# Attention inside a two-layer kernel: the second causal mask moves from TensorE to GpSimd, and half of one mask matmul of the first is cut

## The chip, the core and the metric

The kernel runs on one core of a Trainium2 chip. The metric is device time in microseconds (us) of one execution, the median of several. Engines are named as in the profile: PE is TensorE (PEld its weight loads), DVE is VectorE, ACT is ScalarE, POOL is GpSimd, SP is SyncE, which only issues transfers here. L757 means line 757 of the kernel before. PSUM is the memory that TensorE writes its results to; SBUF is the large on-chip memory.

## The reference, cut to what matters

The program is two transformer-like layers over 32 sequences of 256 tokens with 128 features: attention, a mixture of experts, a state-space layer and a quantised feed-forward layer. Only the attention changes:

```python
q, k, v = (split_heads(q), split_heads(k), split_heads(v))      # 16 heads of 8
scores = jnp.einsum('bhqd,bhkd->bhqk', q, k)
causal = jnp.tril(jnp.ones((Tx, Tx), dtype=bool))               # 256 x 256
scores = jnp.where(causal[None, None], scores, -jnp.inf) / np.sqrt(HEAD_SIZE)
attn = jax.nn.softmax(scores, axis=-1)
out = jnp.einsum('bhqk,bhkd->bhqd', attn, v)
out = out.transpose(0, 2, 1, 3).reshape(Bx, Tx, Ex)
return out @ Wo.T + bo
```

## The kernel before

The stages run one after the other: set-up, `attention_inputs` (normalisation and projections), `attention`, `experts`, `state_space`, `fp4_ffn`. Each engine has its own program, executed in the order in which it is written, and waits on semaphores for the others.

`attention` works in 64 steps. Step n = 2b + f handles eight of the sixteen heads of sequence b (f = 0 or 1). Each score is computed twice. The first time it is laid out with queries on the partitions (`scores`, three units u = 0, 1, 2), and only to find each query's maximum: DVE reduces each unit (`maxima`, L915), splits the negated maxima into three bf16 parts by four small operations (`split_max`, L920 to L923), PE turns them (`turn_max`, L766) and DVE copies them out of PSUM (L927). The second time it is laid out with keys on the partitions (`scores_t`, three units): TensorE adds the negated maximum (the `selm` matmul of L751) to the product of keys and queries, and ACT takes the exponential into `prob0` and `prob1` in SBUF (L876). `values` (L782) then multiplies these with the values.

Both layouts need the causal mask. Before the change both get it on TensorE: a matmul of an identity (`identd`) with a table of 0 and -1e30 (`maskqd` at L731, `maskkd` at L757) is added onto the diagonal blocks in PSUM. Keys and queries use 64 of the 128 rows of the array, so two heads (`par` = 0, 1) pass side by side, and each mask is made of two 64-row halves (`a` = 0, 1): four matmuls for each unit.

The order within a step is written out by hand. In step n PE executes

```python
scores(n + 1, nf, nslot, 0); scores_t(n, f, s, 0); by_query(n - 2, f)
scores(n + 1, nf, nslot, 1); scores_t(n, f, s, 1); (turn_back, project)[f](b - 2, s)
scores(n + 1, nf, nslot, 2); scores_t(n, f, s, 2); values(n - 1, ...); turn_max(n + 1, nf)
```

so the values belong to the step before, and the maxima to the step after. `by_query` (L790) turns the output of step n - 2 back to queries on partitions; DVE normalises it (`normalise`, L932 and L934); `turn_back` (L796, in steps with f = 0) and `project` (L801, f = 1) carry out the output projection of sequence b - 2. DVE's order in a step is maxima 0, normalise, maxima 1, in steps with f = 1 `gate` (L939), maxima 2, the four operations of `split_max`, `turn_max`, and after a step with f = 1 `residual` (L945), which adds the gated output to `xT`, both operands in SBUF. It therefore stands at the beginning of the next step with f = 0. The first `maxima` of that step is queued behind it.

POOL has almost nothing to do in this stage: it copies one sequence's values into `vst` (`take_v`, L688) every second step. ACT takes six exponentials a step, copies the output of `values` (L860) and, with f = 0, the turned output (L864). SP issues the loads of keys and queries, two steps' use ahead, each released by `st_ready`.

Of the kernel before, what the change touches and what calls it, by code (L numbers as in the profile page):

```python
# [17 lines left out]
BF16 = mybir.dt.bfloat16  # L18
# [8 lines left out]
P = 128  # L27
# [23 lines left out]
def bc(ap, shape):  # L51
    return ap.to_broadcast(shape)
# [41 lines left out]
def setup(nc, k, d):  # L94

    ctx = k.ctx
    sem = lambda n: ctx.enter_context(nc.semaphore(n))
# [6 lines left out]
    def load(name, shape, src, t=F32, when=SOON, own=None):  # L104
        tile = (own or sb)(name, shape, t)
        if src is not None:
            when.append((tile[:], src))
        return tile
# [9 lines left out]
    k.sin0 = load("sin0", [P, T], d["c_sin0"])  # L118
    k.cos1 = load("cos1", [P, T], d["c_cos1"], when=LATE)
    k.sin1 = load("sin1", [P, T], d["c_sin1"], when=LATE)  # L120
    halves = {n: load(n, [P, 2, P], None, BF16) for n in ("identd", "maskqd", "maskkd")}
    k.identd, k.maskqd, k.maskkd = (halves[n] for n in ("identd", "maskqd", "maskkd"))
    for n, src in (("identd", "c_identb"), ("maskqd", "c_maskq"), ("maskkd", "c_maskk")):
        for r in range(2):
            SOON.append((halves[n][64 * r:64 * r + 64, :, :], d[src].rearrange("(a p) f -> p a f", a=2)))

# [42 lines left out]
    with lctx:  # L169
# [15 lines left out]
        rows = lsb("s_rows", [NB, 2 * E])  # L185
# [3 lines left out]
        silu_done, mod_ready, steps = sem("silu_c_done"), sem("mod_ready"), sem("setup_steps")  # L189
# [408 lines left out]
def attention(nc, k):  # L598
# [9 lines left out]
    with ctx:  # L608
        sem = lambda n: k.ctx.enter_context(nc.semaphore("a2_" + n))
        sb = lambda n, s, t=F32: ctx.enter_context(nc.sbuf_tensor("a2_" + n, s, t))  # L610
        pb = lambda n, banks=1: ctx.enter_context(nc.psum_tensor("a2_" + n, [P, banks * 512], F32))
        K = HD * NTERM
# [23 lines left out]
        ps_mT = [ps_s[pair_of(f, 2)][:, 0:T // 2].bitcast(BF16) for f in range(2)]  # L636
        stacks = [[sem(f"stacks{f}{s}") for s in range(2)] for f in range(2)]
        (s_ready, max_done, st_ready, exp_done, pv_done, mparts_ready, mT_ready, mT_done, v_done, oT_done, o_ready,
         attn_ready, aT_ready, aT_done, wo_ready, wo_done, zeros, steps) = (sem(n) for n in (
             "s max st exp pv mparts mT mTdone vdone oTdone o attn aT aTdone wo wodone zeros steps").split())  # L640
        nload = 16 * 2 * (1 + len(TERMS))
        block = ctx.enter_context(nc.Block())

# [41 lines left out]
        @block.gpsimd  # L685
        def _(pool):
            def take_v(b, s):
                nc.gpsimd.tensor_copy(vst[s][:, :, :, 0:HD].rearrange("p j h d -> p (j h) d"),  # L688
                                      k.v[:, ds(b * T, T)].rearrange("p (h d) -> p h d", d=HD)).then_inc(v_done, 1)

            for s in range(2):
                nc.gpsimd.memset(vst[s][:, :, :, HD + 1:], 0.0)
                nc.gpsimd.memset(vst[s][:, :, :, HD:HD + 1], 1.0)
                take_v(s, s)
            with pool.Fori(0, NB // 2 - 1) as i:
                for s in range(2):

                    pool.wait_ge(pv_done, 4 * i + 2 * (s + 1))
                    take_v(2 * i + 2 + s, s)

        @block.tensor
        def _(pe):
# [5 lines left out]
            def scores(n, f, s, u):  # L708

                pe.wait_ge(max_done, UNITS * n + u + 1)  # L710
                heads = by_head(f, s)
                pair = ps_s[pair_of(f, u)]
                banks = [pair[:, 0:512], pair[:, 512:1024]]
                if u == 0:
                    for i in range(PI):
                        for par in range(2):
                            q, kk = heads[i][par]
                            nc.tensor.matmul(banks[par][:, i * P:(i + 1) * P], q[:, 0:P], kk[:, 0:P],
                                             start=(i == 0), stop=False, skip_group_check=True)
                    masked = [b.rearrange("p (i t) -> p i t", t=P) for b in banks]  # L720
                else:
                    for i in range(2):
                        for par in range(2):
                            q, kk = heads[2 * (u - 1) + i][par]
                            nc.tensor.matmul(banks[par][:, i * T:(i + 1) * T], q[:, P:T], kk[:, 0:T],
                                             start=(i == 0), stop=False, skip_group_check=True)
                    masked = [b.rearrange("p (i t) -> p i t", t=T)[:, :, P:T] for b in banks]
                for a in range(2):
                    for par in range(2):
                        rows = slice(K * par, K * (par + 1))  # L730
                        last = nc.tensor.matmul(masked[par], k.identd[rows, a, :],  # L731
                                                bc(k.maskqd[rows, a, :].unsqueeze(1), [K, masked[par].shape[1], P]),
                                                start=False, stop=(a == 1), skip_group_check=True)
                last.then_inc(s_ready, 1)

            def scores_t(n, f, s, u):

                pe.wait_ge(exp_done, 6 * n + 2 * u + 2)
                heads = by_head(f, s)
                banks = [ps_t[(2 * u + par) % 3][:] for par in range(2)]  # L740
                at, count = (0, T) if u < 2 else (P, P)
                each = 512 // count
                for i in range(each):
                    g = 2 * u + i if u < 2 else i
                    for w in range(2):
                        for par in range(2):
                            q, kk = heads[g][par]
                            rows = slice(K * par, K * (par + 1))
                            left, right = ((k.selm[rows, g * P:(g + 1) * P], mT[f][rows, at:T]),
                                           (kk[:, at:at + P], q[:, at:T]))[w]  # L750
                            nc.tensor.matmul(banks[par][:, i * count:(i + 1) * count], left, right,  # L751
                                             start=(i == 0 and w == 0), stop=False, skip_group_check=True)
                masked = [b.rearrange("p (i t) -> p i t", t=count)[:, :, 0:P] for b in banks]
                for a in range(2):
                    for par in range(2):
                        rows = slice(K * par, K * (par + 1))
                        last = nc.tensor.matmul(masked[par], k.identd[rows, a, :],  # L757
                                                bc(k.maskkd[rows, a, :].unsqueeze(1), [K, each, P]),
                                                start=False, stop=(a == 1), skip_group_check=True)
                        if a == 1:  # L760
                            last.then_inc(st_ready, 1)

            def turn_max(n, f):
                pe.wait_ge(mparts_ready, n + 1)
# [4 lines left out]
            def values(n, f, b, s):  # L769

                if f == 0:
                    pe.wait_ge(v_done, b + 1)
                pe.wait_ge(exp_done, 6 * n + 9)
                pe.wait_ge(oT_done, n + 1)
                for g in range(2):
                    for j in range(2):
                        for x in range(QH):
                            h = QH * g + x
                            v = vst[s][:, j, HALF * f + h, :]
                            out = ps_oT[VW * x:VW * (x + 1), g * T + j * P:(g + 1) * T]  # L780
                            pt = (prob0, prob1)[j][f][:, h, :]
                            last = nc.tensor.matmul(out, v, pt, start=(j == 0), stop=(j == 1))  # L782
                last.then_inc(pv_done, 1)
# [119 lines left out]
        def _(dve):  # L903
# [38 lines left out]
            def residual(b):  # L942
                dve.wait_ge(wo_done, b + 1)
                x = k.xT[:, ds(b * T, T)]
                nc.vector.tensor_tensor(x, x, gated[:], ALU.add)  # L945
# [12 lines left out]
            def body(b, s, first=False, last=False):  # L958
                ch.start(b + 1)
                for f in range(2):  # L960
                    n = 2 * b + f
                    ahead = not (last and f == 1)
                    nf = 1 - f
                    if ahead:
                        maxima(n + 1, nf, 0)
                    if not first:
                        normalise(n - 2, f, 1 - s, ch.link)
                    if ahead:
                        maxima(n + 1, nf, 1)
                    if f == 1 and old(b):  # L970
                        gate(b - 2)
                    if ahead:
                        maxima(n + 1, nf, 2)
                        split_max(n + 1, ch.link)
                        turn_max(n + 1, nf)
                    if f == 1 and old(b):
                        residual(b - 2)
                ch.close()

            def epilogue():  # L980
# [1220 lines left out]
```

## Time and profile before

| | us |
|---|---|
| median of three runs | 2278.39 (2277.47 to 2279.73) |
| profiled execution | 2280.38 |
| its span, first to last instruction | 2278.1 |
| outside the span | 2.3 |
| steps of the attention, first to last `turn_max` | 203.7 to 635.7 |

The profiled execution lies 2.0 us above the median of the runs. The span is what the trace shows; differences are worked out in it and carried over to the median. In a row of the timeline the first number is the start in us from the beginning of the span and the second the duration; x4 means that four like instructions were merged; the bracket gives the idle time of the engine ahead of the row and what ended it.

### The profile page before, as it was taken

What the parts mean: (1) busy time and instruction counts of PE and PEld (TensorE: products, weight loads), DVE (VectorE), ACT (ScalarE), POOL (GpSimd) and SP (SyncE); (2) the same over time, 40 slices, a digit from 0 to 9 for tenths busy, and PEclk for the clock granted to TensorE, in tenths of its full rate; (3) what the DMA queues carried; (4) which work ended last, traced back from release to release, by engine and by line L of the source; (5) the groups of instructions that cost most, each with busy time, mean ns of one, the idle gap of its engine ahead of it and who ended that gap; (6) DMA issues with size and microseconds to landing.
All of it is one profiled execution on the core that took longest, in us unless ns stands there. A gap on an engine that the chain in (4) does not pass through costs nothing. (4 is left out here: it accounts for less than half of the span.)

```text
span 2278.1 us, 44178 instructions
## 1 busy us (share of the span) xinstructions
PE 1941.2 (85%) x13907; PEld 1356.6 (60%) x13907; DVE 1726.9 (76%) x3616; ACT 1225.8 (54%) x2385; POOL 661.4 (29%) x524
## 2 busy tenths in 40 slices
PE   3775999999959999999999988999989895565565
PEld 2443666666637777777777766666666663333343
DVE  5664888888857777877877855878888885788886
ACT  1442555555547667667667644565655553433442
POOL 0331000000014554554554541121121211344443
PEclk9997999999969999999999998999999997788887
DMA  6564222222200000000000000000000000010100
GB/s 213 158 178 130 80 76 78 77 74 78 70 1 1 1 1 0 0 0 0 0 0 0 1 1 0 0 0 0 0 0 0 0 0 14 33 41 32 41 37 23
DMA packets 113074, 82.00 MB, mean 36 GB/s; under 512 B 14248, under 2 KB 105632, under 8 KB 112384
## 3 DMA queue, kind: packets, MB, share of 16 engines
q1 hardware_dynamic: 109144, 75.09, 11.2%
q10 hardware_dynamic: 3880, 6.28, 0.8%
q8 instruction: 27, 0.44, 0.1%
q14 instruction: 23, 0.19, 0.0%
HBM read 49.83 MB, written 27.30 MB: 34 GB/s over the span
## 5 line engine op out<-in xcount | busy, mean ns | idle before, releaser
L1147 POOL TENSOR_TENSOR b_hidlow<-b_hid,b_hidhigh 128x512 fp32r<-128x512 f32 x272 | 351.3, 1292 | 334.2 <-ACT b_hidhigh L1190 334.2
L876 ACT ACTIVATE a_prob<-a_t 128x512 f32<-128x512 f32 x384 | 208.4, 595 | 171.7 <-PE a_t L757 171.7
L915 DVE TENSOR_REDUCE a_negmax<-a_s 128x4 f32<-128x1024 f32 (+1 forms) x192 | 234.5, 1223 | 44.7 <-PE a_s L731 42.6
L1210 ACT ACTIVATE b_act_g<-b_g 128x512 f32<-128x512 f32 x272 | 162.4, 597 | 166.9 <-PE b_c L1103 164.0
L1321 DVE TENSOR_TENSOR b_gu<-b_act_g,b_u 128x512 f32<-128x512 f32 x256 | 174.6, 682 | 90.4 <-ACT b_act_g L1210 90.3
L1190 ACT CAST b_hidhigh<-b_hid 128x512 fp32r<-128x512 f32 x272 | 167.7, 617 | 44.9 <-DVE b_hid L1330 43.9
L1330 DVE TENSOR_TENSOR b_hid<-b_gu,b_c 128x512 f32<-128x512 f32 x256 | 174.3, 681 | 4.2
L1114 PE MATMUL b_out<-b_hidhigh,b_wdhigh 128*128 128x512 f32 x272 | 154.2, 567 | 1.4 <-POOL b_hidlow L1147 1.4
L1679 POOL TENSOR_TENSOR c_adtu<-upto,c_adt 128x512 f32<-128x512 f32 x64 | 64.7, 1043 | 260.0 <-DVE c_adt L1758 260.0
L688 POOL COPY a_vst<-v 128x256 f32 (+1 forms) x32 | 12.9, 402 | 416.8 <-PE a_oT L782 416.8
L1514 PE MATMUL c_p<-wconv,c_hpad 128*128 128x256 f32 x512 | 122.5, 389 | 0.0
L1098 PE MATMUL b_g<-b_hlow,b_wghigh 128*128 128x512 f32 x272 | 118.0, 434 | 0.0
L1514 PEld LDWEIGHTS c_p<-wconv,c_hpad 128*128 128x128 f32 x512 | 97.4, 195 | 20.0 <-issue 8.3
L1114 PE MATMUL b_out<-b_hidhigh,b_wdlow 128*128 128x512 f32 x272 | 107.3, 395 | 0.0
L1114 PE MATMUL b_out<-b_hidlow,b_wdhigh 128*128 128x512 f32 x272 | 107.1, 394 | 0.0
L1098 PE MATMUL b_g<-b_hhigh,b_wghigh 128*128 128x512 f32 x272 | 106.6, 392 | 0.0
L1098 PE MATMUL b_u<-b_hhigh,b_wuhigh 128*128 128x512 f32 x272 | 106.4, 391 | 0.0
L1098 PE MATMUL b_u<-b_hlow,b_wuhigh 128*128 128x512 f32 x272 | 106.4, 391 | 0.0
L1098 PE MATMUL b_g<-b_hhigh,b_wglow 128*128 128x512 f32 x272 | 106.4, 391 | 0.0
L1098 PE MATMUL b_u<-b_hhigh,b_wulow 128*128 128x512 f32 x272 | 106.1, 390 | 0.0
L751 PE MATMUL a_t<-a_mT,selm 64*128 64x256 bf16 (+1 forms) x1024 | 99.1, 244 | 1.6 <-ACT a_prob L876 1.2
L1103 PE MATMUL b_c<-b_cT,sele 96*128 96x512 bf16 x256 | 100.0, 390 | 0.0
(338 smaller groups left out, 4938.6 us busy)
## 6 DMA issues: line engine op xcount, KB each, us to landing
parts_q<-a_partq SPq DMA_DIRECT2D x128, 128.0 KB, 2.3
a_qst<-parts_q SPq DMA_DIRECT2D x128, 128.0 KB
a_kst<-parts_k SPq DMA_DIRECT2D x256, 48.0 KB
parts_k<-a_partk SPq DMA_DIRECT2D x48, 128.0 KB, 2.4
a_kst<-parts_k SPq DMA_DIRECT2D x128, 32.0 KB
d_xg<-xT SPq DMA_DIRECT2D x16, 256.0 KB, 2.3
d_mod<-modrows SPq DMA_DIRECT2D x16, 256.0 KB, 3.3
out<-xT SPq DMA_DIRECT2D x16, 256.0 KB, 2.0
```

The lines of the kernel that those rows point to most:

```text
L751: nc.tensor.matmul(banks[par][:, i * count:(i + 1) * count], left, right, start=(i == 0 and w == 0), stop=False, skip_group_check=True)
L876: nc.scalar.activation(out, src, ACT.Exp, scale=float(HD) ** -0.5).then_inc(exp_done, 1)
L915: nc.vector.tensor_reduce(out, src, X, ALU.max, negate=True).then_inc(max_done, 1)
L1098: last = nc.tensor.matmul(ps[(p + s) % 2][:], wp[:, w], hp[:], start=(j == 0), stop=(j == 2))
L1103: last = nc.tensor.matmul(ps_c[(p + s) % 2][:], k.sele[:, w], cT[s][:], start=True, stop=True)
L1114: last = nc.tensor.matmul(ps_out[:], wp[:, w], hp[:, slot, :], start=(p == 0 and j == 0), stop=(p == NP - 1 and j == 2))
L1147: nc.gpsimd.tensor_tensor(hidp[1][:, slot, :], hid[:, (p + s) % 2, :], hidp[0][:, slot, :].bitcast(F32), ALU.subtract).then_inc(hlow_done, 1)
L1190: nc.scalar.copy(hidp[0][:, slot_of(s, p), :], hid[:, (p + s) % 2, :]).then_inc(hhigh_done, 1)
L1210: nc.scalar.activation(act_g[:, (p + s) % 2, :], ps_g[(p + s) % 2][:], ACT.Silu).then_inc(silu_done, 1)
L1321: nc.vector.tensor_tensor(gu[:, (p + s) % 2, :], act_g[:, (p + s) % 2, :], ps_u[(p + s) % 2][:], ALU.mult).then_inc(gu_done, 1)
L1330: nc.vector.tensor_tensor(hid[:, (p + s) % 2, :], a, b, ALU.mult).then_inc(hid_done, 1)
L1514: last = nc.tensor.matmul(ps_x[t // 2][:, (t % 2) * DIN:(t % 2 + 1) * DIN], window(t, j), k.wconv[:, j, 0:DIN], start=(j == 0), stop=(j == ...
```

## The change

The transposed scores are no longer masked in PSUM. The four `maskkd` matmuls of each unit of `scores_t` are gone, with the `maskkd` table and its two loads in the set-up, and the last `selm` and key-query matmuls signal ACT instead. After all six exponentials of a step are written, POOL sets the entries above the diagonal to zero in place in SBUF with three affine selects, one for each unit: two over four heads (128 x 512 elements) and one over eight (128 x 1024). POOL waits for the split of the next step's maxima (`mparts_ready`) and for the exponentials; `values` on PE now waits for the selects (`causal_done`) instead of the exponentials. In the first layout the second half of each mask (`a` = 1, rows 64 to 127) covers only columns 64 to 127, the others being zero there: 64 columns for each head instead of 128.

```diff
-    halves = {n: load(n, [P, 2, P], None, BF16) for n in ("identd", "maskqd", "maskkd")}
+    halves = {n: load(n, [P, 2, P], None, BF16) for n in ("identd", "maskqd")}
...
+            zero = pool.to_reg(0.0)
...
+            def causal(n, f):
+
+                pool.wait_ge(mparts_ready, n + 2)
+                pool.wait_ge(exp_done, 6 * n + 9)
+                pool.sem_inc(seen, 1)
+                for u in range(UNITS):
+                    diagonal = prob0[f][:, QH * u:QH * (u + 1), 0:P] if u < 2 else prob1[f][:]
+                    nc.gpsimd.affine_select(diagonal, diagonal, [[0, diagonal.shape[1]], [1, P]], ALU.is_ge, zero,
+                                            base=0, channel_multiplier=-1).then_inc(causal_done, 1)
+
+            causal(0, 0)
+            causal(1, 1)
+            causal(2, 0)
+            causal(3, 1)
             with pool.Fori(0, NB // 2 - 1) as i:
                 for s in range(2):
 
                     pool.wait_ge(pv_done, 4 * i + 2 * (s + 1))
                     take_v(2 * i + 2 + s, s)
+                    for f in range(2):
+                        causal(4 * i + 4 + 2 * s + f, f)
...
-                        last = nc.tensor.matmul(masked[par], k.identd[rows, a, :],
-                                                bc(k.maskqd[rows, a, :].unsqueeze(1), [K, masked[par].shape[1], P]),
+                        above = P // 2 * a
+                        last = nc.tensor.matmul(masked[par][:, :, above:P], k.identd[rows, a, :],
+                                                bc(k.maskqd[rows, a, above:P].unsqueeze(1),
+                                                   [K, masked[par].shape[1], P - above]),
                                                 start=False, stop=(a == 1), skip_group_check=True)
...
-                            nc.tensor.matmul(banks[par][:, i * count:(i + 1) * count], left, right,
-                                             start=(i == 0 and w == 0), stop=False, skip_group_check=True)
-                masked = [b.rearrange("p (i t) -> p i t", t=count)[:, :, 0:P] for b in banks]
-                for a in range(2):
-                    for par in range(2):
-                        rows = slice(K * par, K * (par + 1))
-                        last = nc.tensor.matmul(masked[par], k.identd[rows, a, :],
-                                                bc(k.maskkd[rows, a, :].unsqueeze(1), [K, each, P]),
-                                                start=False, stop=(a == 1), skip_group_check=True)
-                        if a == 1:
-                            last.then_inc(st_ready, 1)
+                            last = nc.tensor.matmul(banks[par][:, i * count:(i + 1) * count], left, right,
+                                                    start=(i == 0 and w == 0), stop=(w == 1), skip_group_check=True)
+                            if i == each - 1 and w == 1:
+                                last.then_inc(st_ready, 1)
...
-                pe.wait_ge(exp_done, 6 * n + 9)
+                pe.wait_ge(causal_done, UNITS * (n + 1))
...
+                if last:
+                    dve.sem_inc(mparts_ready, 1)
```

## Rows read from the trace of the kernel before

**Rows 1.** The page, part 1: busy time, share of the span, instructions.
```profile
PE 1941.2 (85%) x13907; PEld 1356.6 (60%) x13907; DVE 1726.9 (76%) x3616; ACT 1225.8 (54%) x2385; POOL 661.4 (29%) x524
```

**Rows 2.** Busy time by windows: the input stage, then the attention's steady part.
```profile
core 0: us, PE busy (x) PEld busy (x) DVE busy (x) ACT busy (x) POOL busy (x), PEclk, DMA share, GB/s
60.00:180.00 120.00, 88.93 (x396) 53.00 (x394) 80.14 (x133) 55.06 (x126) 40.08 (x30) 0.97 0.65 174
240.00:620.00 380.00, 376.47 (x6206) 246.10 (x6206) 309.08 (x611) 220.47 (x417) 10.87 (x27) 1.00 0.27 77
```

**Rows 3.** Lines L766 and L757 alone: durations, first and last start, forms.
```profile
L766 PE MATMUL a_s<-identb,a_mparts x128: 219/229/314, 203.7 to 635.7; 128*128 128x128 bf16 x128
...
L757 PE MATMUL a_t<-maskkd,identd x768: 269/269/418, 206.2 to 640.1; 64*128 64x256 bf16 x128, 64*128 64x512 bf16 x64
```

**Rows 4.** Who waited for whom, 240 to 620 us: total, times, longest.
```profile
DVE a_negmax L915 <- PE a_s L731: 29.3, 70, 0.5
...
PEld a_s L766 <- DVE a_mparts L923: 10.9, 55, 0.2
...
DVE a_gated L939 <- PE a_oT L801: 4.7, 28, 0.2
```

**Rows 5.** Timeline of one step with f = 0.
```profile
299.92 0.28 PE L766 MATMUL a_s<-identb,a_mparts 128*128 128x128 bf16 x2
...
300.37 0.59 PE L731 MATMUL a_s<-maskqd,identd 64*128 64x512 bf16 x4
...
300.45 0.41 DVE L945 TENSOR_TENSOR xT<-xT,a_gated 128x256 f32 x1
...
301.01 1.22 DVE L915 TENSOR_REDUCE a_negmax<-a_s 128x8 f32<-128x1024 f32 x1
...
301.13 0.21 PEld L757 LDWEIGHTS a_t<-maskkd,identd 64*128 64x128 bf16 x4
...
302.54 0.29 DVE L934 TENSOR_TENSOR a_attn<-a_oT,a_rden 128x128 f32<-128x128 f32 x1
...
302.80 1.23 DVE L915 TENSOR_REDUCE a_negmax<-a_s 128x4 f32<-128x1024 f32 x1
...
303.34 0.44 PE L796 MATMUL a_oT<-ident,a_attn 128*128 128x128 f32 x2
...
303.94 0.38 PE L731 MATMUL a_s<-maskqd,identd 64*128 64x256 bf16 x4
...
304.36 1.22 DVE L915 TENSOR_REDUCE a_negmax<-a_s 128x4 f32<-128x1024 f32 x1 [0.34 <-PE a_s L731]
...
304.41 0.38 ACT L864 COPY a_attnT<-a_oT 128x256 f32<-128x256 f32 x1
...
305.13 1.51 PE L782 MATMUL a_oT<-a_prob,a_vst 128*32 128x256 f32 x32
...
306.25 0.18 DVE L923 TENSOR_TENSOR a_mparts<-a_mrest,a_mparts 128x16 bf16<-128x16 f32 x1
```

**Rows 6.** Timeline of the following step, with f = 1.
```profile
306.57 0.28 PE L766 MATMUL a_s<-identb,a_mparts 128*128 128x128 bf16 x2
...
310.84 0.55 DVE L939 TENSOR_SCALAR a_gated<-a_oT,bo,mod 128x256 f32<-128x256 f32 x1 [0.17 <-PE a_oT L801]
...
313.48 0.23 PE L766 MATMUL a_s<-identb,a_mparts 128*128 128x128 bf16 x1
```

**Rows 7.** POOL's groups by form: busy us, mean ns, idle before.
```profile
L1147 POOL TENSOR_TENSOR b_hidlow<-b_hid,b_hidhigh 128x512 fp32r<-128x512 f32 x272 | 351.3, 1292 | 334.2 <-ACT b_hidhigh L1190 334.2
...
L1682 POOL TENSOR_TENSOR c_skip<-c_xs,dwide 128x1024 f32<-128x1024 f32 x16 | 37.7, 2357 | 177.5 <-ACT c_xs L1642 177.5
...
L688 POOL COPY a_vst<-v 128x256 f32 x30 | 12.1, 403 | 416.8 <-PE a_oT L782 416.8
...
L692 POOL MEMSET a_vst<- 128x736 f32 x2 | 1.4, 712 | 10.2 <-POOLq L440 10.2
```

**Rows 8.** Timeline of POOL at the beginning of the experts stage.
```profile
665.65 3.16 POOL L1140 TENSOR_TENSOR b_wulow<-wu,b_wuhigh 128x1408 fp32r<-128x1408 f32 x1
668.78 3.60 POOL L1140 TENSOR_TENSOR b_wdlow<-wd,b_wdhigh 128x1408 fp32r<-128x1408 f32 x1
```

**Rows 9.** Timeline of DVE in the same stretch.
```profile
658.71 0.68 DVE L1349 TENSOR_TENSOR b_wdlow<-wd,b_wdhigh 128x512 fp32r<-128x512 f32 x1
...
667.85 1.52 DVE L1234 TENSOR_TENSOR b_hlow<-b_hT,b_hhigh 128x512 fp32r<-128x512 f32 x1 [1.62 <-ACT b_hhigh L1184]
```

More of the change, by code:

```diff
@@ L120, in setup @@
     k.sin1 = load("sin1", [P, T], d["c_sin1"], when=LATE)
-    halves = {n: load(n, [P, 2, P], None, BF16) for n in ("identd", "maskqd", "maskkd")}
-    k.identd, k.maskqd, k.maskkd = (halves[n] for n in ("identd", "maskqd", "maskkd"))
-    for n, src in (("identd", "c_identb"), ("maskqd", "c_maskq"), ("maskkd", "c_maskk")):
+    halves = {n: load(n, [P, 2, P], None, BF16) for n in ("identd", "maskqd")}
+    k.identd, k.maskqd = halves["identd"], halves["maskqd"]
+    for n, src in (("identd", "c_identb"), ("maskqd", "c_maskq")):
         for r in range(2):
@@ L638, in attention @@
         (s_ready, max_done, st_ready, exp_done, pv_done, mparts_ready, mT_ready, mT_done, v_done, oT_done, o_ready,
-         attn_ready, aT_ready, aT_done, wo_ready, wo_done, zeros, steps) = (sem(n) for n in (
-             "s max st exp pv mparts mT mTdone vdone oTdone o attn aT aTdone wo wodone zeros steps").split())
+         attn_ready, aT_ready, aT_done, wo_ready, wo_done, causal_done, seen, steps) = (sem(n) for n in (
+             "s max st exp pv mparts mT mTdone vdone oTdone o attn aT aTdone wo wodone causal seen steps").split())
         nload = 16 * 2 * (1 + len(TERMS))
```

## The prediction, written before the changed kernel was run

> **What bounds the kernel now.** I read the page first: PE is the busiest engine of the whole program, and POOL the idlest of the four [rows 1]. That is a mean over stages, so I next took busy time by windows. In the steady part of the attention PE shows 376.47 of 380 us and POOL 10.87 [rows 2]. PE looks like the bound, but the rows of a busy PE overlap; who waits for whom says more. DVE waits for PE's first masks (29.3 us in 70 waits), and PE waits for DVE at the end of each of 55 steps (10.9 us) [rows 4]. So neither engine alone sets the pace: a chain does that runs through DVE and visits PE.
>
> The timeline of a step with f = 0 shows it. I count from the start of `turn_max`, 299.92. The first maxima start at 1.09, when the masks of their unit end (300.37 + 0.59, then 0.05). From there to the end of the second maxima (304.03) is 3.02. Then DVE stands 0.34, until the masks of unit 2 end (303.94 + 0.38 = 304.32). The third maxima take 1.22, the split ends at 306.43 (0.85 later), and the next `turn_max` starts 0.14 after that: 1.09 + 3.02 + 0.34 + 1.22 + 0.85 + 0.14 = 6.66, against 306.57 - 299.92 = 6.65 [rows 5, 6]. In the step with f = 1 (6.91) the wait is 0.17, of `gate` for `project`, and `gate` itself fills DVE [rows 6]. First to last `turn_max`, the 63 periods are 432.0 us, 6.86 each [rows 3].
>
> **What the masks on PE are worth.** Four mask matmuls with 256 columns pass in 0.21 us (two side by side) [rows 5]; four with 512 columns therefore in 0.42. Removed in a step: 0.21 + 0.21 + 0.42 = 0.84 us of PE, twelve matmuls (768 / 64) [rows 3]. The halved `a` = 1 matmuls save half of a pair: 0.105 in unit 0, 0.05 in units 1 and 2, 0.21 together. PE loses 1.05 us of work a step. The chain gets less:
>
> - First maxima: their masks are 0.11 shorter, so they start at 0.98 instead of 1.09. Every step gains 0.11.
> - f = 0: ahead of the last masks of unit 2 PE loses 0.11 + 0.21 + 0.05 + 0.21 + 0.05 = 0.63. One new wait comes up: `turn_back` needs DVE's normalise, ready at 2.91 before, now 2.80, plus about 0.1 to be seen; PE would be there at 3.42 - 0.58 = 2.84 [rows 5], so 0.06 to 0.1 is given back. The masks end at 4.40 - 0.63 + 0.08 = 3.85. The second maxima end at 4.11 - 0.11 = 4.00. The wait of 0.34 is gone, with 0.15 to spare. Gain 0.11 + 0.33 = 0.44.
> - f = 1: the same shift brings `project` forward by more than the 0.17 that `gate` waits [rows 6]. Gain 0.11 + 0.15 = 0.26; DVE is then nearly solid.
>
> 32 x 0.44 + 31 x 0.26 = 22.1 us. The rest of PE's 1.05 is hidden: it becomes idle time ahead of `turn_max`. The two loads less in the set-up I cost at nothing; they are 2 x 32 KB beside the MBs of weights there, and a gain of a few tenths of a us is the other bound. The loads of the attention are released earlier, at a DMA share of 0.27 [rows 2], so nothing there is late.
>
> **What the selects cost POOL.** The trace has no affine select. Bounds for 512 elements: writing alone, 712 ns for 736, hence about 0.5 us; a subtraction of two tensors 1.29 us; for 1024 elements 0.9 and 2.36 us [rows 7]. So the three selects cost between 1.9 and 4.9 us. The nearest row is the copy, one input and one output: 0.403 us for 256 [rows 7]. In proportion: 0.80 + 0.80 + 1.61 = 3.2 us a step. I take that; it also leaves something for the comparison, as the fixed part of the copy is counted twice and four times.
>
> A price from a page: the Trainium skill, GPSIMD Engine Reference, "Elementwise — side-by-side cycle accounting", has a tight loop at 769 ns for 512 elements; by it the sum would be 0.77 + 0.77 + 1.54 = 3.1 us, an estimate, and the forecast would hardly move. No run here shows it.
>
> Is there room? POOL may start when the split ends, about the start of `turn_max` (the exponentials of the step end before that). It must be done when `values` is to start. Before, that was at 5.21 [rows 5]; with 1.05 less work on PE it would be 4.2, but with f = 0 `values` also waits for ACT's copy of the turned output, which ran from 4.49 to 4.87 [rows 5] and will end at about 4.4, so 4.5; with f = 1 for `gate`, about 4.7. `values` takes 1.44 to the next `turn_max` (306.57 - 305.13), so a select ending up to 6.21 - 1.44 = 4.8 (f = 0) or 5.2 (f = 1) delays nothing. 3.2 is hidden with 1.2 to spare; without that cover each 0.1 beyond costs up to 6 us in all. `take_v` stands behind the selects of every second step and adds 0.4 there, needed a step later.
>
> **Where the selects meet DVE.** POOL and DVE can block each other. While a POOL subtraction ran from 665.65 to 668.81, DVE's subtraction of two SBUF tensors started at 667.85, took 1.52 instead of 0.68, and ended at 669.37, 0.56 after POOL; POOL's next one, queued right behind without a wait, took 3.60 instead of 3.16 [rows 8, 9]. So DVE waited for the running POOL instruction to end and got in ahead of the next. The Trainium skill, SBUF — State Buffer, "Who interferes with whom", gives the rule: a DVE instruction with two SBUF inputs and a GpSimd instruction that reads SBUF exclude each other for a whole instruction, and a reduction never takes part; the trace agrees on the first by the 1.52 us.
>
> In the attention one DVE instruction of that kind falls into the time of the selects: `residual`, at 0.53 to 0.94 in every step with f = 0 [rows 5], behind which the first maxima are queued. (The split's small operations have such operands too, but run at 5.3 to 6.1, when POOL is done.) The first select runs from about 0.0 to 0.80. `residual` then ends 0.29 after it (0.41, less the 0.12 by which 0.56 is under 0.68), at 1.09, and the maxima start at about 1.11 instead of 0.98. That costs 0.13 in 30 steps, 3.9 us. Bounds: nothing with a select of 0.5 us, 0.62 x 30 = 19 us with one of 1.29.
>
> The clock stays: granted 0.97 in a stretch where PE was busy 74% [rows 2], and PE will be about 5.5 of 6.5 us.
>
> **Sum.** 22.1 - 3.9 = 18.2 us off 2280.4 gives 2262.2 for the profiled execution; it stood 2.0 above the median, so 2260 measured.
>
> **Rivals** (times on the scale of the median).
> 1. The select is dear. At the price of the two-tensor rows (1.29; 4.9 together) `residual` eats 19 us and `values` is just late: some 2276, no change. It turns at a first select of about 1.4 us (22.1 = 30 x (1.4 + 0.32 - 0.98)). Beyond, `values` waits for POOL: at 1.5 us and 5.7 in all, two steps take 6.7 (to the split, with the late maxima) + 5.7 + 1.8 = 14.2, 7.1 each against 6.86, 15 us slower: 2293. For it: a select compares and chooses beside reading and writing. Against: it reads one tensor, and the rows with one operand are far cheaper. The same section of the GPSIMD Engine Reference of the Trainium skill speaks for it: branching on data costs about 12 cycles an element there, an estimate of 5 us for each 512; no run here shows it.
> 2. POOL keeps DVE out over all three selects. Then `residual` ends at 3.2 + 0.29, the maxima start 2.5 late in 30 steps: 2260 + 2.4 x 30 = about 2332. Against it: DVE got in between two such POOL instructions [rows 8, 9], though once. The Trainium skill, GPSIMD Engine Reference, "Instruction dispatch", warns that a core begins the next Pool instruction as soon as its own share is done; by that rule the hand-over could fail.
> 3. The relief does not reach DVE: another wait of PE (`turn_back` for normalise, `scores_t` for the exponentials, within 0.1 us of each other now) takes the place of the 0.34. Then only 0.11 x 63 - 3.9 = 3 us are won: 2275.
>
> **Chances.** Forecast 0.65, with its own range 2254 to 2271 (selects of 0.5 to 1.1 us); rival 1 0.22, of which about half ends slower; rival 2 0.05; rival 3 0.08. A measurement here tells 0.2%, 4.6 us, from no change. Faster: 0.65 and a little of rival 1, 0.69. Same: rival 3 and the middle of rival 1, 0.14. Slower: 0.17. The range 2254 to 2283 leaves out some 0.04 below and 0.15 above.
>
> **What would show it.** Right: no L757, POOL's three selects of 0.8, 0.8 and 1.6 us from the start of `turn_max`; periods of about 6.35 and 6.65; `residual` stretched to about 0.55 with f = 0; no waits of maxima 2 and `gate` for PE; PE waiting 0.3 or more for the split. Wrong: `values` waiting for POOL (rival 1), `residual` of 3 us (rival 2), maxima 2 still waiting for PE (rival 3), or a clock below 0.95 in the attention.

## The result, and the profile after

| | before | after |
|---|---|---|
| median, us | 2277.93 (four runs) | 2237.96 (2233.24 to 2238.90, four runs) |
| span of the profiled execution, us | 2278.1 | 2236.0 |
| first to last `turn_max`, us | 432.0 | 390.8 |
| step with f = 0 / f = 1, us | 6.65 / 6.91 | 5.96 / 6.30 |

The ratio is 0.9821, with a 95% interval of 0.9804 to 0.9838: 40 us faster. The prediction said 18 and a range down to 2254, so the sign was right and the size was not: the gain is more than twice as large and the time lies below the range. Of the 42.1 us in the span, 41.2 are in the 63 steps. (Every second step with f = 0 is 0.3 to 0.4 longer, before and after: the steps are written as a loop over two sequences, and these are the ones where it starts over. The table and the rows show the others.)

The windows of the steady part after the change, with the columns as in [rows 2]:

```profile
core 0: us, PE busy (x) PEld busy (x) DVE busy (x) ACT busy (x) POOL busy (x), PEclk, DMA share, GB/s
240.00:580.00 340.00, 316.84 (x5474) 212.87 (x5468) 295.26 (x603) 216.35 (x412) 137.31 (x191) 1.00 0.29 84
```

PE was busy 99% and is now at 93%, DVE went from 81% to 87%, POOL from 3% to 40%. The granted clock is still 1.00. First and last `turn_max` (L779 now), answering to [rows 3]:

```profile
L779 PE MATMUL a_s<-identb,a_mparts x128: 219/229/314, 201.3 to 592.1; 128*128 128x128 bf16 x128
```

POOL's groups by form, the new ones beside the copy of [rows 7]:

```profile
L704 POOL TENSOR_SCALAR_AFFINE_SELECT a_prob<-a_prob 128x512 f32<-128x512 f32 x128 | 83.5, 676 | 247.0 <-DVE a_mparts L936 244.2 <-ACT a_prob L889 2.8
L704 POOL TENSOR_SCALAR_AFFINE_SELECT a_prob<-a_prob 128x1024 f32<-128x1024 f32 x64 | 69.7, 1089 | 0.0
...
L688 POOL COPY a_vst<-v 128x256 f32 x30 | 11.8, 392 | 0.0
```

A select costs 0.68 us for 512 elements on the mean and 1.09 for 1024. The timeline of one step with f = 0 answers to [rows 5]; DVE and POOL (three selects merged in one row), then PE:

```profile
312.81 0.29 DVE L940 COPY a_mT<-a_s 128x256 bf16<-128x256 bf16 x1 [0.38 <-PE a_s L779]
313.01 0.58 DVE L958 TENSOR_TENSOR xT<-xT,a_gated 128x256 f32 x1
313.52 1.21 DVE L928 TENSOR_REDUCE a_negmax<-a_s 128x8 f32<-128x1024 f32 x1
314.66 0.24 DVE L945 RECIPROCAL a_rden<-a_oT 128x16 f32<-128x16 f32 x1
314.93 0.29 DVE L947 TENSOR_TENSOR a_attn<-a_oT,a_rden 128x128 f32<-128x128 f32 x1
315.14 2.36 DVE L928 TENSOR_REDUCE a_negmax<-a_s 128x4 f32<-128x1024 f32 x2
...
318.16 0.18 DVE L936 TENSOR_TENSOR a_mparts<-a_mrest,a_mparts 128x16 bf16<-128x16 f32 x1
```

```profile
312.69 2.45 POOL L704 TENSOR_SCALAR_AFFINE_SELECT a_prob<-a_prob 128x512 f32<-128x512 f32 x3 [4.08 <-DVE a_mparts L936]
```

```profile
312.48 0.29 PE L779 MATMUL a_s<-identb,a_mparts 128*128 128x128 bf16 x2 [0.25 <-DVE a_mparts L936]
...
317.00 1.51 PE L795 MATMUL a_oT<-a_prob,a_vst 128*32 128x256 f32 x32 [0.32 <-ACT a_attnT L877]
318.44 0.29 PE L779 MATMUL a_s<-identb,a_mparts 128*128 128x128 bf16 x2
```

Two things are to be seen. DVE works from 312.81 to 318.34 with hardly a gap, and those of its instructions that need nothing from the one ahead start up to 0.08 before its row ends (313.52 + 1.21 = 314.73, but L945 starts at 314.66). Before the change the same instruction started 0.02 after the end of the one ahead. And `turn_max` starts 1.44 after `values` does (318.44 - 317.00), which waited for ACT's copy. The step ahead of it, with f = 1, DVE and PE, answers to [rows 6]:

```profile
307.16 1.23 DVE L928 TENSOR_REDUCE a_negmax<-a_s 128x8 f32<-128x1024 f32 x1 [0.37 <-PE a_s L750]
308.30 0.25 DVE L945 RECIPROCAL a_rden<-a_oT 128x16 f32<-128x16 f32 x1
...
309.92 0.53 DVE L952 TENSOR_SCALAR a_gated<-a_oT,bo,mod 128x256 f32<-128x256 f32 x1
310.38 1.21 DVE L928 TENSOR_REDUCE a_negmax<-a_s 128x4 f32<-128x1024 f32 x1
...
312.25 0.17 DVE L936 TENSOR_TENSOR a_mparts<-a_mrest,a_mparts 128x16 bf16<-128x16 f32 x1
```

```profile
310.73 1.51 PE L795 MATMUL a_oT<-a_prob,a_vst 128*32 128x256 f32 x32
...
312.48 0.29 PE L779 MATMUL a_s<-identb,a_mparts 128*128 128x128 bf16 x2 [0.25 <-DVE a_mparts L936]
```

Here `turn_max` comes 1.75 after `values` and 0.06 after the end of the split (312.42): it waits for DVE. Before the change it came 1.44 after `values` and 0.14 after the split with f = 0 (306.57 - 305.13, 306.57 - 306.43) [rows 5, 6], and the same with f = 1, whose rows, with the `turn_max` at 313.48 [rows 6], give 1.44 and 0.13:

```profile
312.04 1.51 PE L782 MATMUL a_oT<-a_prob,a_vst 128*32 128x256 f32 x32
...
313.17 0.18 DVE L923 TENSOR_TENSOR a_mparts<-a_mrest,a_mparts 128x16 bf16<-128x16 f32 x1
```

In the 53 steps of the steady part before the change the first distance is 1.44 or 1.45, the second 0.11 to 0.15. The prediction overlooked this sign: `turn_max` did not wait for the split then, it stood behind `values` in PE's own queue.

### The profile page after: what moved, and what is told of

It is laid out like the page before. It is cut to its first block and busy times, and to the rows that moved or that the text cites. A ratio compares the mean times of both kernels' runs of the same rounds, so it can differ in the third digit from the quotient of the medians.

```text
span 2236.0 us, 42977 instructions
## 1 busy us (share of the span) xinstructions
PE 1897.8 (85%) x13139; PEld 1329.6 (59%) x13139; DVE 1715.8 (77%) x3616; ACT 1224.8 (55%) x2385; POOL 809.3 (36%) x716
## 5 line engine op out<-in xcount | busy, mean ns | idle before, releaser
L704 POOL TENSOR_SCALAR_AFFINE_SELECT a_prob<-a_prob 128x512 f32<-128x512 f32 (+1 forms) x192 | 150.3, 814 | 247.0 <-DVE a_mparts L936 244.2
L795 PE MATMUL a_oT<-a_prob,a_vst 128*32 128x256 f32 (+1 forms) x2048 | 96.5, 328 | 11.0 <-ACT a_attnT L877 9.0
L315 POOL TENSOR_TENSOR d_htt<-d_htt,d_hex 128x704 f32<-128x704 f32 x32 | 53.6, 1674 | 144.4 <-DVE d_htt L308 144.4
```

The lines of the kernel that those rows point to most:

```text
L315: link(nc.gpsimd.tensor_tensor(tt, tt, ex, ALU.subtract))
L704: nc.gpsimd.affine_select(diagonal, diagonal, [[0, diagonal.shape[1]], [1, P]], ALU.is_ge, zero, base=0, channel_multiplier=-1).then_inc(c ...
```

## The experiments

Two theories were set against each other. Theory 1 is the prediction's: a chain through DVE set the step, and PE's relief counts only where DVE's listed waits are. Theory 2 is formed from the rows above: PE's queue set the step, from one end to the other, and DVE followed with waits for PE too short to be listed; the change made PE short enough for DVE (f = 1) and ACT's copy ahead of `values` (f = 0) to take over. Every kernel was timed against the kernel before on the same chip, whose median was 2279.83 for the first four and 2280.56 for the others. "Steps" is the time from the first to the last `turn_max`.

| kernel | median, us | ratio (95%) | steps, us | f = 0 / f = 1 |
|---|---|---|---|---|
| before | | 1 | 432.0 | 6.65 / 6.91 |
| the change | 2237.96 | 0.9821 (0.9804 to 0.9838) | 390.8 | 5.96 / 6.30 |
| `e1_half_only` | 2267.56 | 0.9945 (0.9928 to 0.9961) | 419.4 | 6.44 / 6.69 |
| `e8_selects_only` | 2279.26 | 0.9999 (0.9990 to 1.0009) | 431.3 | 6.65 / 6.91 |
| `e6_act_gate_before` | 2278.69 | 0.9996 (0.9987 to 1.0006) | 431.5 | 6.65 / 6.91 |
| `e3_no_selects` | 2241.72 | 0.9831 (0.9815 to 0.9848) | 391.9 | 5.97 / 6.31 |
| `e7_act_gate_after` | 2230.53 | 0.9777 (0.9761 to 0.9793) | 386.9 | 5.96 / 6.17 |
| `e2_no_half` | 2248.19 | 0.9855 (0.9839 to 0.9872) | 399.8 | 6.12 / 6.42 |
| `e4_double_selects` | 2253.36 | 0.9878 (0.9861 to 0.9894) | 405.2 | 6.58 / 6.31 |
| `e5_no_split_wait` | 2269.78 | 0.9948 (0.9931 to 0.9965) | 423.0 | 6.33 / 7.04 |

**The halved mask alone (e1).** The kernel before, with `above = P // 2 * a` and the shorter column ranges of L731 as in the change, and nothing else.

> The kernel before with one part of the change alone: the a = 1 mask matmuls of the first layout cover 64 columns a head instead of 128; both masks stay on TensorE. PE loses 0.21 us a step (0.105 + 0.05 + 0.05). Theory 1, as the prediction had it (a chain through DVE sets the step, PE is only visited): the first maxima start 0.11 earlier, the rest is hidden, 0.11 x 63 = 7 us, about 2271. Theory 2 (PE's own queue set the step before the change: turn_max starts 1.44 us after values in both kinds of step, DVE follows with waits too short to be listed): all of it counts, 0.21 x 63 = 13 us, about 2265.

0.9945 is 12.5 us, and the step falls by 0.21 with f = 0 and 0.22 with f = 1: every column taken from PE counts in full. The 0.11 that was expected of theory 1 is refuted, but it is less than the prediction's own bullets give. By them the listed wait of 0.34 hands on all of the 0.21 with f = 0, and `project` comes 0.155 earlier with f = 1: 32 x 0.21 + 31 x 0.155 = 11.5 us. The time cannot tell that from 13. The step with f = 1 can, as it fell by 0.22 and not by 0.155. Its end:

```profile
307.31 1.51 PE L784 MATMUL a_oT<-a_prob,a_vst 128*32 128x256 f32 x32
...
308.50 0.18 DVE L925 TENSOR_TENSOR a_mparts<-a_mrest,a_mparts 128x16 bf16<-128x16 f32 x1
308.75 0.29 PE L768 MATMUL a_s<-identb,a_mparts 128*128 128x128 bf16 x2
```

`turn_max` still comes 1.44 after `values`, but only 0.07 after the split instead of 0.13. DVE gained the 0.155 of the bullets, PE gained 0.06 more, and the step went with PE.

**The selects alone (e8).** The kernel before with the `causal` functions of the change on POOL and `pe.wait_ge(causal_done, ...)` ahead of `values`; `maskkd` stays.

> The kernel before with the other addition alone: both masks stay on TensorE, and the three affine selects of each step run on POOL as well (they zero what is zero already), with values waiting for them as in the change. Theory 1: DVE sets the step, so residual, stretched to about 0.59 by the first select in steps with f = 0, delays the first maxima by 0.03 to 0.1 in 30 steps: 1 to 3 us slower. Theory 2: PE sets the step and DVE has the room: within 1 us of the kernel before.

No difference: POOL's 2.3 us a step and the stretched `residual` are free. The run does not tell the theories apart, though. Its interval is 2 us wide to each side, where theory 1 gave 1 to 3 us, and `residual`, at 0.51, ends 0.05 before the first maxima start, which is at 1.09 after `turn_max` as before:

```profile
298.91 0.51 DVE L963 TENSOR_TENSOR xT<-xT,a_gated 128x256 f32 x1
299.47 1.23 DVE L933 TENSOR_REDUCE a_negmax<-a_s 128x8 f32<-128x1024 f32 x1
```

**`gate` on ACT, in the kernel before (e6).**

```diff
-                nc.vector.tensor_scalar(gated[:], ps_wo, k.bo[:], k.mod[:, 0, 2, ds(b, 1)], ALU.add, ALU.mult
-                                        ).then_inc(wo_done, 1)
+                nc.scalar.activation(gated[:], ps_wo, ACT.Identity, bias=gbo[:, ds(b, 1)],
+                                     scale=k.mod[:, 0, 2, ds(b, 1)]).then_inc(wo_done, 1)
```

> The kernel before with gate moved from DVE to ACT (one activation with scale and bias, gate times bias made once). It takes 0.46 us of work and the listed wait of 0.17 from DVE in every step with f = 1. Theory 1: that chain gets 0.63 shorter in 30 steps, 19 us, about 2259. Theory 2: PE sets the step, nothing is won: 2276 to 2279.

No difference, and the waits of DVE show where the time went (the step with f = 1; `gate` would stand between the two):

```profile
309.30 1.23 DVE L925 TENSOR_REDUCE a_negmax<-a_s 128x4 f32<-128x1024 f32 x1
311.13 1.22 DVE L925 TENSOR_REDUCE a_negmax<-a_s 128x4 f32<-128x1024 f32 x1 [0.60 <-PE a_s L733]
```

The 0.63 taken from DVE came back as a wait of 0.60 for PE: the third maxima start 4.71 after `turn_max` (at 306.42 in this run) and started at 4.73 before, because the masks of their unit end then. `gate` was not on the path that set the step. The 19 us of theory 1 had left this wait out; with it, the prediction's chain too would have gained only 0.02 in each of 30 steps. So this run shows that DVE's work was free at this place, and not which engine held `turn_max`: that rests on the step of e1 with f = 1 and on the 1.44 in every step.

**The change without the selects (e3).** The calls of `causal` are out, and `values` waits for `exp_done`; the transposed scores stay unmasked.

> The changed kernel without the affine selects; values waits for the exponentials again. The transposed scores are then not masked at all, so this leaves out a part of the computation. It prices the relief of PE without what POOL adds. Theory 1: the selects cost what the prediction gave them, 3.9 us, so 2234. Theory 2: the steps with f = 0 are set by the copy of the turned output ahead of values, and residual ends in time for all but some 15 of them: within 1 us of the changed kernel, 2237 to 2238.

0.9831 against 0.9821, the intervals overlapping, and steps that agree within 0.01: the selects cost nothing that can be measured.

**`gate` on ACT, in the changed kernel (e7).** The edit of e6.

> The changed kernel with gate moved from DVE to ACT, the same edit that moved nothing in the kernel before. Theory 2 (the bound has passed from PE to DVE in the steps with f = 1, where DVE now works without a gap from its first maxima to the split): these steps fall from 6.30 to about 5.96, where values, 1.44 before turn_max and released by ACT, sets them; steps with f = 0 stay. 0.34 x 30 = 10 us: a ratio of about 0.978 to the kernel before. If PE still set the step: 0.982, as the change itself.

The edit that did nothing before now wins: the ratio is 0.9777, and this kernel beats both others. The steps themselves give less than expected, 3.9 us and not 10: f = 1 falls to 6.17 and not to 5.96. The third maxima now wait 0.22 for PE, and the split still ends 0.06 or 0.07 before `turn_max` in all of these steps. In every second one, as here, ACT's activation of 0.57 also holds `values` until 1.44 before `turn_max`:

```profile
310.74 1.22 DVE L938 TENSOR_REDUCE a_negmax<-a_s 128x4 f32<-128x1024 f32 x1 [0.22 <-PE a_s L752]
...
312.62 0.17 DVE L946 TENSOR_TENSOR a_mparts<-a_mrest,a_mparts 128x16 bf16<-128x16 f32 x1
```

```profile
311.42 1.51 PE L797 MATMUL a_oT<-a_prob,a_vst 128*32 128x256 f32 x32 [0.28 <-ACT a_gated L884]
312.86 0.28 PE L781 MATMUL a_s<-identb,a_mparts 128*128 128x128 bf16 x2
```

So the 0.978 that was expected was met by luck: some 6 of the 10 us lie outside the steps and are not explained. The time outside the steps differs between the profiled executions by up to 5 us (1841.9 here, 1845.2 in the change, 1847.1 in e3).

**The change without the halved mask (e2).** L731 as before, full width.

> The changed kernel with the a = 1 matmuls of the first mask full again: only the move of the second mask is left. Theory 2: with PE relieved, DVE sets the steps and only the first unit's 0.105 reaches it (the first maxima at 1.09 instead of 0.98): 0.11 x 31 in steps with f = 1, and at most that with f = 0, where the copy of the turned output sets values: 3.4 to 7 us slower than the changed kernel, ratio 0.9836 to 0.9851. If PE still set the step, 13 us, 0.988.

0.9855: 7.7 us slower than the change by the ratios, a little above what theory 2 gave (9.0 in the steps; with f = 0 the later exponentials push ACT's copy and with it `values` by 0.16). In the steps, the same halving was worth 12.6 us in e1. The times alone could not tell these two apart; by the steps, its worth depends on what else PE carries.

**The selects twice (e4).** A second triple like the first, behind a wait for it.

> The changed kernel with the three selects of each step carried out twice, one triple after the other. POOL needs about 4.7 us a step instead of 2.3 to 2.5. By the prediction's deadline (done by 4.8 after turn_max with f = 0, 5.2 with f = 1) they end at 5.0 and 4.8: 0.2 x 30, 6 us slower than the changed kernel. Theory 2 has values at 4.52 with f = 0 and PE without any room there: turn_max 0.2 to 0.6 later in 30 steps, 12 us slower, ratio 0.987; with f = 1 nothing. If the selects had room for any price: no change.

0.9878, 13 us slower than the change, as theory 2 had it. In both kinds of step `values` waits for POOL; with f = 1 (the first two rows) `turn_max` still comes later than 1.44 after it and is set by the split, with f = 0 (the last two) it comes at 1.44. PE, two steps:

```profile
302.59 1.51 PE L801 MATMUL a_oT<-a_prob,a_vst 128*32 128x256 f32 x32 [0.27 <-POOL a_prob L710]
304.18 0.28 PE L785 MATMUL a_s<-identb,a_mparts 128*128 128x128 bf16 x2
...
309.31 1.51 PE L801 MATMUL a_oT<-a_prob,a_vst 128*32 128x256 f32 x32 [0.56 <-POOL a_prob L710]
310.75 0.28 PE L785 MATMUL a_s<-identb,a_mparts 128*128 128x128 bf16 x2
```

**The selects without the wait for the split (e5).** `pool.wait_ge(mparts_ready, n + 2)` is out.

> The changed kernel without POOL's wait for the split of the next maxima: the selects start when the last exponential of their step is written, 5.3 to 5.6 us after turn_max, while DVE does the four small operations of the split (5.05 to 5.85 with f = 0, 5.45 to 6.25 with f = 1), whose operands lie in SBUF. If POOL and DVE exclude each other by whole instructions, two of the four wait for a select of 0.63 each and the split ends 0.9 to 1.1 later: 57 to 69 us slower than the changed kernel, ratio about 1.007 to 1.012. If such small operations slip through: no change, 0.982, with selects that end earlier.

0.9948: 29 us slower than the change, half of the price that was expected. The mechanism is there, DVE and POOL in one step with f = 1:

```profile
305.10 0.17 DVE L933 TENSOR_TENSOR a_mrest<-a_negmax,a_mparts 128x16 f32<-128x16 f32 x1
305.31 0.54 DVE L934 CAST a_mparts<-a_mrest 128x16 bf16<-128x16 f32 x1
305.88 0.55 DVE L935 TENSOR_TENSOR a_mparts<-a_mrest,a_mparts 128x16 bf16<-128x16 f32 x1
```

```profile
305.18 2.27 POOL L703 TENSOR_SCALAR_AFFINE_SELECT a_prob<-a_prob 128x512 f32<-128x512 f32 x3 [4.19 <-ACT a_prob L888]
```

Two operations of 0.17 took 0.54 and 0.55. Each was held by 0.37, and not for a whole select of 0.63; the first of them, a cast, has one input only. With f = 0 one operation is caught in nearly every step. Of the change's gain, some 70% would be lost by starting the selects at once.

## Why the prediction was wrong, point by point

**What bounds the kernel.** This step failed: "neither engine alone sets the pace: a chain does that runs through DVE and visits PE". PE's queue set it: `turn_max` came 1.44 after `values` in every step, and in e1 the step with f = 1 fell by PE's 0.22 and not by the 0.155 of the chain. DVE followed only some 0.07 behind: its split ended 0.13 to 0.14 before `turn_max`, against 0.06 where `turn_max` waits for it. The sum of the chain agreed with the step to 0.01, which made it look proved, but where two engines go in step, every sum along either of them closes. The idle rows of PE's weight loads ahead of `turn_max` [rows 4] were read as PE waiting for DVE; in PE's own rows `turn_max` came 1.44 after `values`, the same as after the change where nothing but `values` holds it.

**What the masks are worth.** The relief of PE was sized well: 1.05 us, of which e1 confirms 0.21 as 0.21. What the chain would keep of it was sized too low, 6.34 and 6.65 against 5.96 and 6.30. With f = 0 the first maxima started at 1.04 and not at 1.11; from there to the end of the third it took 3.98 (313.52 to 317.50) and not 4.24; from the split to `turn_max` 0.10 and not 0.14. With f = 1 the last two were 4.43, not 4.71, and 0.06, not 0.13. Together 0.38 and 0.35 a step, 0.38 x 32 + 0.35 x 31 = 23 us, which is the difference (41.2 - 18.2). Three parts make it up.

First, some 10 us: the 3.02 (and its like with f = 1) was taken as DVE's own work, but normalise and the second maxima also waited for PE in it. The rows before the change:

```profile
301.55 0.66 PE L790 MATMUL a_oT<-ident,a_oT 128*128 128x128 f32 x4
...
302.25 0.26 DVE L932 RECIPROCAL a_rden<-a_oT 128x16 f32<-128x16 f32 x1
302.37 0.38 PE L731 MATMUL a_s<-maskqd,identd 64*128 64x256 bf16 x4
```

Normalise starts 0.04 after the row of `by_query` ends (302.21), and the second maxima, at 302.80, 0.05 after the row of their masks (302.75), just as the first maxima start 0.05 after theirs. Over the steady part these distances are 0.03 to 0.05 in every step before the change and 0.15 to 0.21 after it. In DVE's own rows they started 0.02 after, or 0.03 before, the row ahead had ended, where DVE without a wait starts up to 0.08 before. Waits that short carry no bracket, and the prediction took the absence of a bracket for the absence of a wait. They come to 0.17 with f = 0 and 0.15 with f = 1.

Second, some 9 us: the prediction laid DVE's rows end to end where a listed wait would vanish and behind `residual`. There, too, the next row starts 0.07 to 0.09 before the end of the one ahead, which makes, with rows that are shorter by 0.01 or 0.02, 0.16 and 0.12. Third, some 3.5 us: the 0.14 and 0.13 from the split to `turn_max` were kept, although they held the wait behind `values`, 0.04 and 0.07. The rest is rounding.

**The selects.** 0.80, 0.80 and 1.61 were expected by the copy's rate; measured were 0.63 to 0.68, and 1.09, some 2.3 us a step in place of 3.2, inside the bounds of 1.9 to 4.9. The room was there: with f = 0 they end at 2.66 after `turn_max` (312.69 + 2.45 - 312.48), `values` starts at 4.52 where 4.5 was said. Rival 1 did not occur. e4 shows one half of it, `values` waiting for POOL, at twice the price: 13 us slower than the change, but still 28 faster than before. The other half, a dear first select ahead of `residual`, was not tried.

**POOL and DVE.** The mechanism was right: `residual` took 0.58 instead of 0.41, with f = 0 only, and DVE got in between two selects, so rival 2 did not occur. It ended at 1.11 after `turn_max`, where 1.09 was said, and that is luck: the first select was shorter than the 0.80 assumed, but started 0.21 after `turn_max` and not with it. The term was 3.9 us, and e3 finds nothing, because `values`, not DVE, sets the steps with f = 0; in every second one, moreover, the loop starts over and the first maxima wait some 0.25 for PE in any case. The rule of the Trainium skill, SBUF — State Buffer, "Who interferes with whom", that a DVE instruction with two SBUF inputs contends with a GpSimd instruction that reads SBUF, agrees with the 0.58 of `residual`. In e5 even operations of 16 elements are held, 0.54 for 0.17.

**Rival 3** did not occur: no wait of the second or third maxima for PE is left, listed or not: they start 0.07 or 0.08 before the row ahead ends in the shown steps. Of the sign "PE waiting 0.3 or more for the split", a part came: 0.25 to 0.41 with f = 1, nothing with f = 0. The clock stayed at 1.00.

## What to carry to other kernels

An unlisted wait is not a missing wait: compare the start of an instruction with the end of the one ahead, and with how close the same engine packs its instructions where nothing holds it (here 0.08 of overlap). Where two engines are in step, the one that waits on its own queue sets the pace; a distance that is the same in unlike steps (here `values` to `turn_max`, 1.44) gives it away. An edit that takes work from one engine alone is the cheapest test, but first see what that engine would wait for next: e6 ran into such a wait. The same edit may be worth nothing before a change and something after it.

## What the runs showed of the hardware

An affine select on POOL cost 0.63 us for 128 x 512 fp32 elements when undisturbed and 1.09 for 128 x 1024, in place: about 0.9 ns for each further element, near the memset's rate and far from the subtraction's 1.29 and 2.36 [rows 7]. Work that DVE does on 16 elements can be tripled in time by a POOL instruction beside it (0.17 to 0.54 and 0.55 in e5). DVE instructions that nothing holds can start before the recorded end of the one ahead: normalise and the second maxima by 0.07 to 0.09, in every step of the steady part after the change.
